# A two-layer cross-attention kernel: exponentials ahead of the mask copy, the causal cut in the copied mask, and a new order of the first tile

**Profile.** One profiled execution on the slowest core, in us unless ns is written; L12 is line 12 of the kernel. 1 busy time (PEld: TensorE's weight loads), 2 busy tenths in 40 slices (PEclk: granted clock), 3 DMA queues, 4 the chain that ended last, 5 costly groups with the idle time before them and its releaser, 6 DMA issues.

```text
span 2550.0 us, 34311 instructions
## 1 busy us (share of the span) xinstructions
PE 2464.3 (97%) x12104; PEld 2052.0 (80%) x12104; DVE 1493.9 (59%) x2128; ACT 1287.7 (50%) x1894; POOL 953.4 (37%) x669
## 2 busy tenths in 40 slices
PE   8899999999999999999999999999999999999995
PEld 7788888888888888888888787887878788787874
DVE  5656544565445655456532766566676656666667
ACT  5544434444344443444433565555555555655554
POOL 4632222322323223232222244544444454444445
PEclk9999999999999999999999999999999999999998
DMA  6711222112221122211252111211212111121200
GB/s 217 235 31 61 87 87 83 36 55 86 86 82 40 50 86 86 82 46 44 71 170 91 50 59 34 68 57 66 75 66 75 38 48 54 66 75 66 75 17 33
DMA packets 150892, 187.10 MB, mean 73 GB/s; under 512 B 58032, under 2 KB 66480, under 8 KB 150832
## 3 DMA queue, kind: packets, MB, share of 16 engines
q1 hardware_dynamic: 150832, 186.30, 22.2%
HBM read 110.25 MB, written 75.76 MB: 73 GB/s over the span
## 4 chain that ended last, share of the span: by engine, by line
PE 51%; issue 20%; POOL 16%; DVE 9%; ACT 3%; DMA 1%; POOLq 0%; SPq 0%; DVEq 0%; ACTq 0%
PE mlp L1309 17%; PE mlp L1331 13%; PE acc L1450 7%; PE acc L1358 6%; POOL probs L430 3%; POOL out_sb L465 2%; POOL q_lo L443 2%; POOL xo_lo L447 2%; POOL out_sb L467 2%; DVE row_max L954 2%; DVE probs L956 2%; PE acc L1432 2%; PE turned L1408 2%; PE acc L1433 1%; DVE pT_lo L984 1%
## 5 line engine op out<-in xcount | busy, mean ns | idle before, releaser
L430 POOL TENSOR_TENSOR probs<-probs,row_inv 128x1024 f32<-128x1024 f32 x126 | 240.5, 1908 | 769.5 <-DVE row_inv L977 545.7
L917 DVE TENSOR_TENSOR g_lo<-g_full,g_hi 128x512 fp32r<-128x512 f32 x256 | 216.3, 846 | 410.6 <-ACT g_hi L686 410.1
L619 ACT ACTIVATE probs<-probs 128x1024 f32<-128x1024 f32 x126 | 133.6, 1061 | 418.3 <-DVE probs L956 418.2
L680 ACT ACTIVATE g_full<-mlp,bias 128x512 f32<-128x512 f32 x256 | 176.1, 688 | 265.9 <-PE mlp L1309 264.7
L931 DVE TENSOR_TENSOR x_res<-mlp,x_res 128x512 f32<-128x512 f32 x192 | 132.1, 688 | 173.0 <-PE mlp L1331 172.2
L965 DVE TENSOR_REDUCE row_sum<-probs 128x16 f32<-128x1024 f32 x126 | 153.6, 1219 | 126.8 <-ACT probs L619 126.8
L447 POOL TENSOR_TENSOR xo_lo<-x_res,xo_hi 128x512 fp32r<-128x512 f32 x64 | 83.3, 1302 | 335.8 <-ACT xo_hi L694 335.8
L1309 PE MATMUL mlp<-h_hi,w1b_hi 128*128 128x512 f32 x512 | 204.2, 399 | 4.4 <-ACT g_full L680 4.4
L1358 PE MATMUL acc<-xo_hi,wq_hi 128*128 128x512 f32 x512 | 202.5, 395 | 5.2 <-DVE k_lo L1151 4.1
L1331 PE MATMUL mlp<-g_hi,w2b_hi 128*128 128x512 f32 x512 | 204.4, 399 | 0.3
L1309 PE MATMUL mlp<-h_hi,w1a_hi 128*128 128x512 f32 x512 | 200.8, 392 | 0.0
(11 more groups left out here) (185 smaller groups left out, 6073.9 us busy)
## 6 DMA issues: line engine op xcount, KB each, us to landing
x_in<-in_xT SPq DMA_DIRECT2D x16, 1024.0 KB, 7.3
x_res<-in_xT SPq DMA_DIRECT2D x16, 1024.0 KB, 12.4
x_hi_scratch<-h_hi SPq DMA_DIRECT2D x16, 1024.0 KB, 9.2
x_lo_scratch<-h_lo SPq DMA_DIRECT2D x16, 1024.0 KB, 11.3
y_scratch<-x_res SPq DMA_DIRECT2D x16, 1024.0 KB, 4.7
h_hi<-x_hi_scratch SPq DMA_DIRECT2D x16, 1024.0 KB, 5.4
h_lo<-x_lo_scratch SPq DMA_DIRECT2D x16, 1024.0 KB, 7.9
x_res<-y_scratch SPq DMA_DIRECT2D x16, 1024.0 KB, 5.3
```

What stands on the lines that cost most here:

```text
L430: pool.tensor_tensor(p3, p3, row_inv[:, c % 2].unsqueeze(2).to_broadcast([P, HEADS, S]), ALU.mult).then_inc(probs_ready, 1)
L619: act.activation(probs_of(a, c), probs_of(a, c), ACT.Exp, scale=SCALE).then_inc(exp_made, 1)
L680: act.activation(g_full[:, j % 2], mlp[:, j % 2], ACT.Gelu_apprx_tanh, bias=b1[:, JH * second + j:JH * second + j + 1]).then_inc(gelu_made, 1)
L917: dve.tensor_tensor(g_lo[:, j % 4], g_full[:, j % 2], g_hi[:, j % 4], ALU.subtract).then_inc(g_lo_made, 1)
```

**Old kernel.**

| | before |
|---|---|
| median of 3 runs | 2550.44 us (2550.15 to 2550.56) |
| profiled execution, its own time | 2551.89 us |
| profiled execution, span | 2550.0 us |
| granted TensorE clock, mean of the core | 0.994 of full speed |
| TensorE busy | 2464.3 us (97%) |
| VectorE busy | 1493.9 us (59%) |
| ScalarE busy | 1287.7 us (50%) |
| GpSimd busy | 953.4 us (37%) |

**Computes.**

```python
# layer 0
q = x @ Wq + bq; k = ctx @ Wk + bk; v = ctx @ Wv + bv
a = softmax(q k^T / sqrt(32))              # per head, 64 keys
x = x + (a v) @ Wo + bo
x = x + gelu(x @ W1 + b1) @ W2 + b2        # 512 -> 2048 -> 512
# layer 1
Q, K, V = relu(x @ Wq.T + bq), relu(ctx @ Wk.T + bk), relu(ctx @ Wv.T + bv)
s = Q K^T / sqrt(32)
s = where(key row sums to 0, NEG, s)
s = where(tril == 0, NEG, s)               # cuts something only for the first 64 queries of a batch
a = softmax(s) * (query row does not sum to 0)
out = layer_norm(a V + x, gamma, beta)
```

**Patch.** In layer 1 the exponential of a chunk is issued ahead of the mask copy for the next chunk. The causal cut is put into a second copy of the mask (`neg_cut`, made by VectorE once for each batch), which ScalarE copies into the first query block of the first tile of a batch; the two VectorE operations on each score bank go. In layer 0 the queries of the fourth chunk come ahead of the scores of the third on TensorE, ahead of the third exponential on ScalarE, and ahead of the third shift on VectorE. In the first tile the lists of all engines get another order, and two operations are cut into parts.

```diff
+    neg_cut = at("neg_cut", [P, S], F32, shared + 5 * KB)
         def k0_bank(g):
-            return mlp[:, g] if g < 2 else acc[:, g - 2]
+            return acc[:, g] if g < 2 else mlp[:, g - 2]
# gpsimd, opening
                 low_values(a, 0)
+                low_values(a, 1)
                 low_kv(10)
-                low_values(a, 1)
                 low_kv(11)
                 low_values(a, 2)
+                low_values(a, 3)
                 low_kv(12)
-                low_values(a, 3)
# scalar, preset
-                act.activation(scores_of(a, c).rearrange("p b (h s) -> p (b h) s", s=S),
-                               neg[:].unsqueeze(1).to_broadcast([P, HEADS, S]), ACT.Copy).then_inc(neg_preset, 1)
+                s3 = scores_of(a, c).rearrange("p b (h s) -> p (b h) s", s=S)
+                cut = 0
+                if a.u == 0:
+                    cut = HC
+                    act.wait_ge(neg_cut_made, half - 7)
+                    act.activation(s3[:, :cut], neg_cut[:].unsqueeze(1).to_broadcast([P, cut, S]), ACT.Copy)
+                act.activation(s3[:, cut:], neg[:].unsqueeze(1).to_broadcast([P, HEADS - cut, S]),
+                               ACT.Copy).then_inc(neg_preset, 1)
# scalar, body
+                exps(a, 0)
                 preset_next(second, a, 0)
-                exps(a, 0)
...
                 high_probs(a, 0)
-                if second:
-                    queries(second, a, 3)
+                queries(second, a, 3)
                 exps(a, 2)
                 preset_next(second, a, 2)
-                if not second:
-                    queries(second, a, 3)
# scalar, opening
-                split_high(wq0[0], raw[1], 2, qo_hi_made)
                 act.wait_ge(bias_loaded, 16)
-                for g in range(C):
-                    high_keys(g)
+                for h in range(2):
+                    act.activation(wq0[0][:, 2 * h:2 * h + 2], raw[1][:, 2 * h:2 * h + 2], ACT.Copy).then_inc(qo_hi_made, 1)
+                    high_keys(2 * h)
+                    high_keys(2 * h + 1)
...
                 rectify(11)
-                high_kv(10, kv_masked, 3)
                 low_parts(a, 1)
                 high_probs(a, 3)
                 values(a, 1)
+                high_kv(10, kv_masked, 3)
+                low_parts(a, 2)
                 high_kv(11, kv_masked, 4)
-                low_parts(a, 2)
+                values(a, 2)
                 act.wait_ge(kvw_lo_made, 7)
                 act.wait_ge(w1_loaded, 16 * JH)
                 high_w1(0)
-                values(a, 2)
                 low_parts(a, 3)
-                high_kv(12, kv_masked, 5)
                 values(a, 3)
                 high_w1(1)
+                high_kv(12, kv_masked, 5)
                 high_kv(13, kv_masked, 6)
-                high_kv(14, kv_masked, 7)
                 for c in range(C):
                     hidden_in(a, c)
                 split_x(1)
+                high_kv(14, kv_masked, 7)
# vector, shift
-                if second and a.u == 0:
-                    masked = scores[:, 0].rearrange("p (h s) -> p h s", s=S)
-                    count = 8 * (a.half - NT // 2) + 2 * c
-                    dve.tensor_tensor(masked, masked, tri[:, 0].unsqueeze(1).to_broadcast([P, HC, S]),
-                                      ALU.mult).then_inc(causal_made, 1)
-                    dve.wait_ge(causal_made, count + 1)
-                    dve.tensor_tensor(masked, masked, tri[:, 1].unsqueeze(1).to_broadcast([P, HC, S]),
-                                      ALU.add).then_inc(causal_made, 1)
-                    dve.wait_ge(causal_made, count + 2)
+            def cut_mask(half):
+                dve.wait_ge(neg_loaded, 16 * (half - 7))
+                dve.tensor_tensor(neg_cut[:], neg[:], tri[:, 1], ALU.min).then_inc(neg_cut_made, 1)
# vector, body
-                shift(second, a, 2)
                 if not second:
                     low_queries(a, 3)
+                shift(second, a, 2)
...
                 if a is None and not second:
+                    cut_mask(NT // 2)
...
                 add_mlp(second, m, 6)
+                if a is not None and a.u == 1:
+                    cut_mask(a.half + 1)
                 block_stats(a, 0)
# vector, opening
-                split_low(wq0[0], wq0[1], raw[1], 2, qo_hi_made, qo_lo_made, 0)
                 dve.wait_ge(bias_loaded, 16)
-                for g in range(C):
-                    low_keys(g)
+                for h in range(2):
+                    cs = slice(2 * h, 2 * h + 2)
+                    dve.wait_ge(qo_hi_made, h + 1)
+                    dve.tensor_tensor(wq0[1][:, cs], raw[1][:, cs], wq0[0][:, cs], ALU.subtract).then_inc(qo_lo_made, 1)
+                    low_keys(2 * h)
+                    low_keys(2 * h + 1)
...
+                values(a, 2)
                 sum_values(12)
-                values(a, 2)
+                values(a, 3)
                 sum_values(13)
-                values(a, 3)
...
-                dve.tensor_tensor(w1[0][1][:, 0:4], w1_raw[0][:, 0:4], w1[0][0][:, 0:4], ALU.subtract).then_inc(w1_lo_made, 1)
+                for j in range(4):
+                    op = dve.tensor_tensor(w1[0][1][:, j], w1_raw[0][:, j], w1[0][0][:, j], ALU.subtract)
+                op.then_inc(w1_lo_made, 1)
                 sum_values(14)
-                low_kv(14)
                 for c in range(C):
                     add_attention(a, c)
                 sum_values(15)
+                low_kv(14)
                 low_kv(15)
# tensor, body, layer 0 (layer 1 had this order)
-                    score(second, a, 2)
-                    queries(second, a, 3)
+                queries(second, a, 3)
+                score(second, a, 2)
# tensor, kv_group
                 if g < 6:
-                    kv_low_done(pe, g - 4)
+                    kv_low_done(pe, g - 2)
# tensor, opening: the row sums (ones_r x ctx) move from behind kv_group(5) to behind first_keys()
-                kv_low_done(pe, 2)
+                kv_low_done(pe, 0)
                 queries(False, a, 0)
-                kv_low_done(pe, 3)
+                kv_low_done(pe, 1)
                 queries(False, a, 1)
```

More of the change, by code:

```diff
@@ L189, in build_layers @@
         q_ready, q_read, q_hi_made, q_lo_made = sem("q_ready"), sem("q_read"), sem("q_hi_made"), sem("q_lo_made")
-        s_ready, causal_made, max_made, shifted = sem("s_ready"), sem("causal_made"), sem("max_made"), sem("shifted")
+        s_ready, max_made, shifted = sem("s_ready"), sem("max_made"), sem("shifted")
         exp_made, sum_made, inv_made, kept = sem("exp_made"), sem("sum_made"), sem("inv_made"), sem("kept")
         probs_ready, t_ready = sem("probs_ready"), sem("t_ready")
-        neg_preset, neg_loaded = sem("neg_preset"), sem("neg_loaded")
+        neg_preset, neg_loaded, neg_cut_made = sem("neg_preset"), sem("neg_loaded"), sem("neg_cut_made")
         pT_hi_made, pT_lo_made = sem("pT_hi_made"), sem("pT_lo_made")
@@ L1476, in body @@
                 then(second, m, 0)
-                if second:
[L1478 to L1481, removed]
-                    queries(second, a, 3)
-                    score(second, a, 2)
-                    then(second, m, 2)
-                    turn(second, a, 1)
+                queries(second, a, 2)
+                score(second, a, 1)
+                then(second, m, 1)
+                turn(second, a, 0)
+                queries(second, a, 3)
+                score(second, a, 2)
+                then(second, m, 2)
+                turn(second, a, 1)
+                if second:
                     then(second, m, 3)
@@ L1488, in body @@
                 else:
[L1489 to L1496, removed]
                     score(second, a, 3)
@@ L1563, in opening @@
                 first_keys()
-                kv_low_done(pe, 2)
-                queries(False, a, 0)
-                kv_low_done(pe, 3)
-                queries(False, a, 1)
-                kv_group(4)
-                kv_group(5)
                 pe.wait_ge(ones_set, 1)
@@ L1574, in opening @@
                 mm.then_inc(rows_summed, 1)
+                kv_low_done(pe, 0)
+                queries(False, a, 0)
+                kv_low_done(pe, 1)
+                queries(False, a, 1)
+                kv_group(4)
+                kv_group(5)
                 score(False, a, 0)
```

**Effect.** The kernel now needs 2.2% less time.

The kernel takes 2494.35 us (median of 4 runs, 2494.15 to 2497.88) against 2550.5 us before: a ratio of 0.9778, 95% interval 0.9763 to 0.9793, or 56 us less. The forecast was 29 us less, with 2512 us as its lower end. The profiled execution took 2494.15 us, with a span of 2492.3 us.

The account below looks back on a forecast made before the run. The prediction took TensorE, busy 97% of the span, as the bound. From 2550.4 us it took 17 us for layer 1, 8 us for layer 0 and 4 us for the opening and later reorderings: 2521 us, between 2512 and 2535.

Parts of the forecast that it names:

- the causal cuts: Layer 1, a batch's first tile: two cuts of 0.42 us and their gaps go, so the first exponential starts 0.9 us earlier.
- The exponential ahead of the copy: Layer 1: the table load runs while ScalarE waits for the shift, so the exponential starts 2.3 us earlier.
- the wait before the turn: Layer 1: TensorE's wait before turning the first chunk's probabilities, 20.5 us in 15 waits outside the last tile, vanishes.
- The price of the later copy: Layer 1: the mask copy ends about when the next score product wants to start, giving back 0.2 us per tile.
- Layer 1 in all: Layer 1: waits before the first turn vanish, less what the later mask copy gives back; gain about 17 us.
- Layer 0: Low queries of the fourth chunk, ordered ahead of the third shift and exponential, end 8.7 us of waits; about 8 us.
- TensorE's 86 us of idle time: Whole kernel: TensorE is busy 97% of the span, and its idle time is all that reordering can win.
- The opening: First tile: the shorter wait for the low keys and the later reorderings, counted as 4 us in all.
- The wait for the low keys: Opening: TensorE's 4.1 us wait shrinks to about 1 us, as row sums fill it and two keys suffice.
- the later reorderings: Opening: they may win or lose some; included in the 4 us counted in all.
- The strongest way to a slower kernel: Layer 1: load still behind shift holds score products 1.28 us in 16 tiles; VectorE delays seven batches 3 us; about 2559 us.

**Why the prediction came out too small.**

**The main cause: the causal cuts cost far more than the one place where they were counted.** The kernel took 56 us less, and 29 us were forecast. The prediction took the two cut operations of VectorE as a delay of 0.9 us ahead of the first exponential in a batch's first tile, and put them at nothing in the other three chunks without a reason. They stood ahead of all four shifts. Putting back only the cuts of the second to fourth chunk made the new kernel 13.2 us slower (1.71 us in each of eight tiles), and putting back the fourth chunk's alone made it 6.8 us slower. VectorE has no room ahead of the fourth shift: in the new kernel, where nothing is cut there, the shift still begins only 0.1 us after VectorE ends the addition before it. With the cuts of the last three chunks put back it began 1.8 us later behind the same MLP product, the 0.92 us of the third chunk's cut and of the fourth's. Behind that shift come the last exponential, the table load for gelu and the gelu itself, and TensorE stood three times: before the MLP product that follows the third turn, before the second chunk's value product and before the fourth turn. These waits were in the list of the kernel before, with 4.4, 5.1 and 2.1 us and eight waits each, exactly one for each first tile; the prediction left them out of its sum. In the new kernel TensorE's records leave 0.3 us in the whole of layer 1.

**The exponential ahead of the copy: right.** The forecast was that copy and table load (1.03 and 1.28 us) leave the path, since the load then runs while ScalarE waits for the shift. The trace after shows the load finished 2 us before the exponential, and with the copy put back ahead the wait before the turn came back in all 15 tiles, the kernel took 15.5 us more, and the late waits stayed away. The Trainium skill, ScalarE: Activation LUTs, section "What ACT_TABLE_LOAD costs", gives a load 1283 ns and a further drain of about 1380 ns. The 1.28 us agree. The drain does not show here: with the copy put back ahead, the load starts 0.01 us behind the copy and the exponential 0.02 us behind the load, so here a switch costs the load alone.

**The price of the later copy: a real hold, but mostly not a new one.** The forecast took off 0.2 us for each of 16 tiles because the second score product must wait for the copy. It does begin 0.14 us behind the copy. But in the first tile of a batch it had done so before as well, at 1704.26 us (the prediction has 1704.23 us, and took it for the time at which the product would start unhindered): it followed the product before it by 0.37 us, and in the new kernel by 0.39 us, against 0.23 us in a stream. So next to nothing was given back there; in the second tile the distance grew from 0.23 to 0.30 us.

**Layer 1 in all:** 17 us were forecast, 39.7 us were measured over the stretch. The first tile of a batch fell from 75.13 to 71.06 us, the second from 71.87 to 70.97 us. Undoing the cuts alone costs 2.64 us of the 4.07 us, undoing the order alone 1.21 us; the remaining 0.2 us appear only with both. Over the layer that is about 21 us for the cuts, 16 us for the order (eight first tiles, seven second ones) and 2 us for both together. A further 1.2 us was chance: in the profiled execution of the kernel before, one first tile took 76.37 us because the granted clock fell in it. So of the 22.7 us that layer 1 won beyond the forecast, some 14 us are the late cuts (8 times 1.71 us); the other 9 us are that tile and sizes in terms that were counted, above all waits longer than listed and the copy's price.

**Layer 0: mechanism right, term too small.** 8 us were forecast from a listed wait of 8.7 us; the stretch lost 11.6 us, and the old order put back cost 11.0 us. Each listed wait of 0.58 us was worth about 0.8 us a tile: the list counts idle time from the modelled end of a matmul, 0.16 us later than the next one would have started in a stream, and the second product after the wait came 0.07 us late. For the same reason TensorE's 86 us of idle time were not, as the prediction had it, all that order could win: its busy time fell too, by 10.5 us over the whole span.

**Between the layers: a cost that the prediction did not have.** With the first cut mask made on VectorE, the stretch from layer 0's last projection to layer 1's first queries grew from 110.57 to 111.78 us, and TensorE stands 1.0 us in it before an MLP product. That wait is in the trace of every kernel here that makes the mask (the new one and five others); with all cuts back on VectorE and no mask made it is absent, and the stretch is 110.51 us. Without this cost layer 0 would have lost nearly 13 us, 15 tiles of 0.85 us.

**The opening: 4 us forecast, 6.7 us measured, and the cause open in part.** The wait for the low keys vanished, and with it a stretch at a lower clock. But with the old beginning put back alone the median rose by only 2.9 us, in runs that overlap with the new kernel's, and the opening in its trace was 1.2 us longer. In the new kernel a value product then stands for 2.4 us, which takes back part of the gain. The new kernel and five others with the same opening took 95.1 to 98.9 us for it, so 6.7 us between two executions may be off by 2 us. By subtraction the rest lies in the later reorderings, which the prediction left at "may win or lose some"; no run puts them back, so this is not shown.

The strongest way to a slower kernel did not come about: the table load still behind the shift, and VectorE held up by the loaded mask ahead of its last MLP addition. The load did not follow the shift, and VectorE's waits for the loaded mask (5.8 us in seven batches) delayed no MLP product: no regular tile of layer 1 has a listed wait left.

**What to carry to other kernels.**

When an operation goes from an engine, look for every place where it stood and follow the last of them to the engine that bounds the kernel: small delays on an engine without gaps add up, and the wait that they cause can be listed under another engine's name. In the list of waits, compare the number of waits with the number of tiles that have the feature; a count that matches is a lead, even if the releaser is another engine. Count a wait of TensorE as longer than listed when the records of its matmuls overlap. And follow a new operation to everything that waits for it, at the start as well: the mask made once for a batch cost 1.2 us in the one place where much was queued behind it.

**What was not expected of the hardware.**

In the kernel before, TensorE stood 4.1 us in the opening, and soon behind it eight products followed at 0.43 us each instead of 0.23 us; the granted clock of 24 to 30 us was 0.76 of full speed, so for part of it the engine ran at 1.2 instead of 2.4 GHz. The 24 query products took 7.19 us there against 5.47 us after. With a wait of 3.3 us in the same place, when the old beginning was put back into the new kernel, the clock stayed at 1.00 and the products took 5.62 us. So the waits of 4.1 and 3.3 us differed by 1.6 us in what they cost behind them.

The length of the wait alone did not decide it. In layer 1 of the kernel before, a wait of 1.90 us before a turn was followed by products 0.43 us apart, while five waits of 1.87 or 1.88 us in the same place of other batches were not. The stretch behind the one of 1.90 us, with a granted clock of 0.66:

```profile
1562.00:1567.00 5.00, 4.66 (x18) 3.99 (x19) 3.77 (x7) 2.97 (x4) 1.85 (x3) 0.66 0.01 3
```
